# Two of five score spreads in fp32r halves, two more unread products, and a different instruction order in a graph attention kernel

## The chip, the cores and the metric

One Trainium2 chip, all 8 cores, each with its own eighth of the batch and no exchange between them. The metric is the device time of one execution in microseconds, that of the slowest core. Lower is better.

## The reference

x is [128 graphs, 64 nodes, 256 features], adj is 64 x 64. A two-layer graph attention network with a feed-forward block, a residual and two layer norms:

```python
def _gat_heads(x, adj, W, a):
    Wh = jnp.einsum('bnf,hfo->bhno', x, W)
    f1 = jnp.einsum('bhno,ho->bhn', Wh, a[:, :O])
    f2 = jnp.einsum('bhno,ho->bhn', Wh, a[:, O:])
    e = f1[:, :, :, None] + f2[:, :, None, :]
    e = jnp.where(e > 0, e, LEAKY_ALPHA * e)
    e = jnp.where(adj[None, None] > 0, e, NEG_INF)
    attn = jax.nn.softmax(e, axis=-1)
    return jnp.einsum('bhnm,bhmo->bhno', attn, Wh)
...
h = jax.nn.elu(_gat_heads(enc_inputs, adj, W_heads, a_heads))      # 4 heads
out = jax.nn.elu(_gat_heads(h, adj, W_out[None], a_out[None])[:, 0])
y = jnp.maximum(out @ w1 + b1, 0.0) @ w2 + b2 + out
...
return _layernorm(x + layernorm(y) * ln_gamma + ln_beta)
```

## The kernel before

A core has 16 graphs, that is 8 tiles of 128 rows (two graphs each) in 4 chunks of two tiles. Everything sits in SBUF; the loads (9 MB) go out on SyncE's queue in a fixed order.

**First attention layer.** `score_terms` multiplies a chunk by weights folded with a (8 columns for a tile: f1 and f2 of 4 heads) into PSUM; `f_copy` brings them to `f12`. Scores are made by unit: units 0 and 1 are one tile each, units 2, 3 and 4 two tiles (512 score columns). `score_spread(u)` on TensorE adds up in PSUM the mask (a bf16 product) and f2 spread along the rows: VectorE or GpSimd first multiplies an identity by f2 (`diag`, 128 x 512; GpSimd for units 3 and 4 in `spread_late_f2`, VectorE for the others in `spread_f2`), and a product with `block_ones` sums it. That product is in full fp32. Then softmax in pieces (`scores_1`, `shift_1`, `exp_1`, `softmax_1`), a transpose (`att_transpose`), and a copy into the operand form.

Chunk 0 is projected first and then attended (`first_product`, `first_attend`, fp32 for the latter). Chunks 1 to 3 are attended first (`attend`, giving Y), then multiplied by the head weights (`head_high`, `head_low`). Large products run in fp32r: an operand is split in a high part (rounded to fp32r, by ScalarE) and a low part (the rest, by VectorE or GpSimd), and high x high, high x low and low x high are added: `x_high`/`x_low`, `w_high`/`w_low`, `wo_high`/`wo_low`, `y_high`/`y_low`, `h_high`/`h_low`.

**Second layer.** `project_high`/`project_low` with W_out, scores of runs of tiles (`score_spread_2` and on), `attend_2`, ELU, `ffn_in`, `relu`, `ffn_out`, then the two norms on VectorE with powers on GpSimd (`stats_1`, `gamma_1`, `residual_1`, `stats_2`, `norm_2`), run after run; runs 0 to 2 are two tiles, 3 and 4 one.

**What sets the order.** Each engine's program is a list of such calls written out by hand (the blocks `sp`, `pool`, `act`, `dve`, `pe`). An engine works its list in order, and each call begins with the semaphore waits that it needs. On TensorE also stand `warm_early` (line 1298) and `warm_scores` (line 1304), products of `block_ones` with itself whose results nobody reads.

Names in the rows: `diag` and `e_all` are the spread f2 and the scores, `f` is `f12`, `att1T` the first layer's attention transposed, `place_Wo` also the projected rows, `place_xT` also the ELU result turned, `place_Wot` also the sum before the first norm, `xr` the residual rows and the output, `rs` a power. Calls and lines that the prediction follows: `score_terms` 1077, `score_spread` 1105, 1108, 1110, `att_transpose` 1118, `first_product` 1133 to 1135, `first_attend` 1148, `attend` 1162, `head_low` 1181, `project_low` 1206, `spread_late_f2` 310, `x_low` 304, `shift_1` 768, `y_low` 808, `o_finish` 859, `gamma_1` 912, `norm_2` 935.

Of the kernel before, what the change touches and what calls it, by code (L numbers as in the profile page):

```python
# [5 lines left out]
F32 = mybir.dt.float32  # L6
# [7 lines left out]
P = 128  # L14
# [8 lines left out]
POOL_SPREADS, POOL_SHIFTS = (3, 4), (3,)  # L23
F1_ON_PE = (0, 1)
# [7 lines left out]
def build(nc, x_nodes, x_cols, x_rows, W_first, W, W_last_t, W_out, W_out_t, w12, a_rows, rows3, out):  # L32
# [11 lines left out]
    with ExitStack() as ctx:  # L44
# [51 lines left out]
        nmx1, z1 = (sb(n, [TILES * HD]) for n in ("nmx1", "z1"))  # L96
        att1T = sb("att1T", [2 * T, HD, P], F32R)
# [46 lines left out]
        scaled = sem("scaled")  # L144
# [92 lines left out]
        def _(sp):  # L237
# [36 lines left out]
        def _(pool):  # L274
# [80 lines left out]
            w_low(1)  # L355
            zeros()
            w_low(2)
            w_low(3)
            wo_low(0)
            spread_late_f2(3)  # L360
            wo_low(1)
            wo_low(2)
            x_low(1)
            wo_low(3)
# [3 lines left out]
            less_max(3)  # L368
            x_low(2)
            spread_late_f2(4)  # L370
            h_low(0, 3)
            add_beta()
# [5 lines left out]
            x_low(3)  # L378
            h_low(2, 0)
            h_low(2, 1)  # L380
            h_low(2, 2)
            inverse_1(0)
            h_low(2, 3)
            add_b2(1)
            inverse_2(0)
            h_low(3, 0)
            h_low(3, 1)
# [12 lines left out]
        def _(act):  # L400
# [173 lines left out]
            score_weights_copy()  # L574
            w_high(2)
            wo_high(0)
            xw_copy(0)
            w_high(3)
            scores_low(0)
            xw_copy(1)  # L580
            scores_low(1)
            exp_1(0)
            exp_1(1)
            wo_high(1)
            wo_high(2)
            pt_copy()
            xw_copy(2)
# [3 lines left out]
            wo_high(3)  # L591
            h_exps(0, 0)
            h_ramp(0, 0)
            h_exps(0, 1)
            h_exps(0, 2)
            h_ramp(0, 1)
            pt_high(2)
            h_exps(0, 3)
            h_high(0, 0)
            h_ramp(0, 2)  # L600
            h_high(0, 1)
            wo_columns_high()
            h_ramp(0, 3)
            y_high(1, 0)
            h_high(0, 2)
            x_high(2)
            y_high(1, 1)
            h_high(0, 3)
            exp_1(3)
            h_exps(1, 0)  # L610
            h_exps(1, 1)
            h_ramp(1, 0)
            h_ramp(1, 1)
            x_high(3)
            pt_high(3)
            h_exps(1, 2)
            h_exps(1, 3)
            h_ramp(1, 2)
            w_copy(0, 1)
            h_ramp(1, 3)  # L620
            y_high(2, 0)
            w_copy(0, 0)
            h_high(1, 0)
            h_high(1, 1)
            h_high(1, 2)
            y_high(2, 1)
            exp_2(0)
            h_high(1, 3)
            h_exps(2, 0)
            pt2_copy(0)  # L630
# [3 lines left out]
            h_exps(2, 2)  # L634
            h_ramp(2, 0)
            ot_copy(0)
            h_ramp(2, 1)
            pt_high(4)
            h_ramp(2, 2)
            w_copy(1, 0)  # L640
            relu(0)
            h_exps(2, 3)
            h_high(2, 0)
            h_high(2, 1)
            h_ramp(2, 3)
            w_copy(1, 1)
            h_high(2, 2)
            y_high(3, 0)
            h_high(2, 3)
            exp_2(1)  # L650
            y_high(3, 1)
            pt2_copy(1)
            o_exps(1)
            w_copy(2, 1)
            h_exps(3, 0)
            w_copy(2, 0)
            h_ramp(3, 0)
            ot_copy(1)
            h_high(3, 0)
            h_exps(3, 1)  # L660
            exp_2(2)
            h_ramp(3, 1)
            h_exps(3, 2)
            relu(1)
            h_high(3, 1)
            h_exps(3, 3)
            h_ramp(3, 2)
            h_ramp(3, 3)
            h_high(3, 2)
            pt2_copy(2)  # L670
            h_high(3, 3)
            o_exps(2)
# [884 lines left out]
```

## Time and profile before

| | |
|---|---|
| runs | 115.55, 115.0, 115.4 us, median 115.4 |
| the profiled execution | 115.73 us |
| its slowest core (6) from first to last instruction | 114.0 us |
| all cores, same execution | 112.3 to 114.0 us |
| TensorE busy on core 6 | 102.7 us, 90% of the span |
| VectorE, ScalarE, GpSimd busy | 82.9, 74.3, 60.0 us |
| loaded from HBM | 8.04 MB, nearly all in the first 30 us |

The span is that of one core's instructions; the execution's own time lies 1.73 us above it (start and end of the program). A busy TensorE is not TensorE at its peak: a matmul's shown duration has its latency in it, and what it costs in a dense stretch is the step to the next one's end, which the chain of waits shows.

### The profile page before, as it was taken

Reading aid. Unit: us, or ns where it says so; the run is one execution under the profiler, and the core shown is the slowest. Engines: PE = TensorE matmul, PEld = TensorE weight load, DVE = VectorE, ACT = ScalarE, POOL = GpSimd, SP = SyncE. Lnnn points to the kernel's source line nnn. Section 1 sums busy time; section 2 is a strip of 40 time slices with the busy share of each in tenths; the row PEclk is TensorE's granted clock in tenths of the full one; section 3 lists DMA queues with packets and bytes.
Section 4 is the critical chain, followed back from the end, with each engine's and each line's share of the span. In section 5 each row is a group of like instructions: output and inputs, shape, how many; then the busy total and the mean of one; then the engine's idle time right before and its main releaser. Section 6 shows DMA issues by size and latency. Waiting matters only on the chain.

```text
span 114.0 us, 2146 instructions; the slowest of 8 cores (112.3 to 114.0 us)
## 1 busy us (share of the span) xinstructions
PE 102.7 (90%) x754; PEld 96.5 (85%) x754; DVE 82.9 (73%) x227; ACT 74.3 (65%) x156; POOL 60.0 (53%) x54
## 2 busy tenths in 40 slices
PE   5999999999999899999999999999999998979100
PEld 5989788999899899899999899999999997869000
DVE  3677656986779796479696739968646968787990
ACT  4422189688999389898657894927899739285000
POOL 4409853009997799969349066513715900222440
PEclk9999958999999999999999999999999999999985
DMA  3799899998000000000000000000000200020005
GB/s 84 178 315 311 273 362 303 333 353 308 12 6 0 0 3 0 0 6 0 0 0 0 6 0 0 0 0 6 3 0 0 92 0 12 2 90 0 0 0 184
DMA packets 3195, 9.23 MB, mean 81 GB/s; under 512 B 360, under 2 KB 624, under 8 KB 2800
## 3 DMA queue, kind: packets, MB, share of 16 engines
q1 hardware_dynamic: 3168, 9.08, 24.8%
q8 instruction: 6, 0.10, 0.4%
q14 instruction: 5, 0.04, 0.2%
q10 hardware_dynamic: 16, 0.01, 0.0%
HBM read 8.04 MB, written 1.05 MB: 80 GB/s over the span
## 4 chain that ended last, share of the span: by engine, by line
PE 76%; DVE 13%; ACT 4%; issue 3%; DVEq 0%
PE ps L1206 6%; PE ps L1201 6%; PE ps L1200 6%; PE ps L1181 5%; PE ps L1291 5%; PE ps L1174 4%; PE ps L1173 4%; PE ps L1162 4%; PE ps L1110 4%; PE ps L1148 3%; PE ps L1276 3%; PE ps L1298 3%; PE ps L1087 3%; DVE Y_lo L808 2%; PE ps L1133 2%
## 5 line engine op out<-in xcount | busy, mean ns | idle before, releaser
L324 POOL TENSOR_TENSOR h_lo<-h_full,h_hi 128x512 fp32r<-128x512 f32 x16 | 21.0, 1326 | 9.2 <-ACT h_hi L404 9.0
L1200 PE MATMUL ps<-Wo_hi,h_hi 128*128 128x258 f32 x64 | 16.9, 291 | 0.0
L1201 PE MATMUL ps<-Wo_lo,h_hi 128*128 128x258 f32 x64 | 16.3, 283 | 0.0
L813 DVE SCALAR_TENSOR_TENSOR h_full<-h_full,ps 128x512 f32<-128x512 f32 x16 | 10.9, 686 | 6.3 <-ACT h_full L489 6.1
L1173 PE MATMUL ps<-Y_hi,W_hi 128*128 128x256 f32 x48 | 12.6, 293 | 0.0
L1200 PEld LDWEIGHTS ps<-Wo_hi,h_hi 128*128 128x128 f32 x64 | 12.1, 189 | 0.0
L1201 PEld LDWEIGHTS ps<-Wo_lo,h_hi 128*128 128x128 f32 x64 | 12.1, 189 | 0.0
L1174 PE MATMUL ps<-Y_hi,W_lo 128*128 128x256 f32 x48 | 12.1, 282 | 0.0
L1206 PE MATMUL ps<-Wo_hi,h_lo 128*128 128x258 f32 x64 | 11.4, 285 | 0.0
L484 ACT ACTIVATE h_full<-ps 128x512 f32<-128x512 f32 x16 | 9.5, 594 | 2.8 <-PE ps L1181 2.1
L489 ACT ACTIVATE h_full<-h_full,ones 128x512 f32<-128x512 f32 x16 | 11.2, 716 | 0.0
L404 ACT ACTIVATE h_hi<-h_full 128x512 fp32r<-128x512 f32 x16 | 9.7, 627 | 0.3
L350 POOL TENSOR_TENSOR rs<-ve,half 128x2 f32<-128x2 f32 (+1 forms) x5 | 3.5, 698 | 11.0 <-DVE ve L887 10.9
L1206 PEld LDWEIGHTS ps<-Wo_hi,h_lo 128*128 128x128 f32 x64 | 9.2, 189 | 0.0
L1174 PEld LDWEIGHTS ps<-Y_hi,W_lo 128*128 128x128 f32 x48 | 9.1, 190 | 0.1
L1173 PEld LDWEIGHTS ps<-Y_hi,W_hi 128*128 128x128 f32 x48 | 9.1, 190 | 0.1
L292 POOL TENSOR_TENSOR W_lo<-place_W,W_hi 128x512 fp32r<-128x512 f32 x4 | 5.1, 1276 | 7.4 <-ACT W_hi L404 7.4
L1276 PE MATMUL ps<-place_xT,w_sb 128*128 128x256 f32 (+1 forms) x40 | 7.9, 342 | 0.7 <-DVE place_xT L859 0.7
L1181 PE MATMUL ps<-Y_lo,W_hi 128*128 128x256 f32 x48 | 8.2, 293 | 0.3 <-DVE Y_lo L808 0.3
L1291 PE MATMUL ps<-w_sb,place_W 128*128 128x256 f32 x32 | 7.9, 379 | 0.0
L808 DVE TENSOR_TENSOR Y_lo<-ps,Y_hi 128x1024 fp32r<-128x1024 f32 x6 | 7.3, 1222 | 0.7 <-ACT Y_hi L404 0.7
L304 POOL TENSOR_TENSOR x_lo<-place_x,x_hi 128x1024 fp32r<-128x1024 f32 x3 | 7.6, 2543 | 0.0
(147 smaller groups left out, 291.7 us busy)
## 6 DMA issues: line engine op xcount, KB each, us to landing
place_x<-in_x_nodes SPq DMA_DIRECT2D x3, 512.0 KB, 15.7
place_xT<-in_x_cols SPq DMA_DIRECT2D x4, 256.0 KB, 9.9
place_Wo<-in_W_out SPq DMA_DIRECT2D x1, 1024.0 KB, 10.3
place_Wot<-in_W_out_t SPq DMA_DIRECT2D x1, 1024.0 KB, 14.7
xr<-in_x_rows SPq DMA_DIRECT2D x1, 1024.0 KB, 20.7
place_W<-in_W SPq DMA_DIRECT2D x3, 256.0 KB, 6.6
out<-xr SPq DMA_DIRECT2D x3, 256.0 KB, 2.0
w_sb<-in_w SPq DMA_DIRECT2D x1, 512.0 KB, 18.1
```

The lines of the kernel that those rows point to most:

```text
L324: g_.tensor_sub(h_lo[:, h], h_full[:, h], h_hi[:, h].bitcast(F32)).then_inc(h_lo_s, 1)
L404: return s_.activation(dst, src, ACT.Copy)
L489: s_.activation(h_full[:, h], h_full[:, h], ACT.Relu, bias=ones[:, 0:1], scale=-1.0).then_inc(h_min, 1)
L813: v_.scalar_tensor_tensor(h_full[:, h], h_full[:, h], -1.0, ps[:, h], ALU.mult, ALU.max).then_inc(h_elu, 1)
L1173: mm(place, W_hi[:, h, ft, o], Y_hi[:, ft, h], start=ft == 0 and ot == 0, stop=False)
L1174: mm(place, W_lo[:, h, ft, o], Y_hi[:, ft, h], start=False, stop=False)
L1181: ins = mm(place, W_hi[:, h, ft, o], Y_lo[:, ft, h], start=False, stop=ot == OT - 1 and ft == FT - 1)
L1200: mm(place, h_hi[:, h, n], Wo_hi[:, h * OT + i], start=h == 0 and i == 0, stop=False)
L1201: mm(place, h_hi[:, h, n], Wo_lo[:, h * OT + i], start=False, stop=False)
L1206: ins = mm(ps[:, 4 + t, 0:WC], h_lo[:, h, n], Wo_hi[:, h * OT + i], start=False, stop=h == HD - 1 and i == OT - 1)
L1276: ins = mm(ps[:, RUN_BANKS[j], ft * n:(ft + 1) * n], w1_sb[:, ot, ft * P:(ft + 1) * P], oT[:, r, ot], start=ot == 0, stop=ot == OT - 1)
L1291: ins = mm(place, h1[:, t, ft], w2_sb[:, ft], start=ft == 0 and j not in TURNED, stop=ft == FT - 1)
```

## The change

1. **Spread by halves.** For units 3 and 4, f2 is split in a part rounded to fp32r and the rest, and `block_ones` gets an fp32r copy (`split_f2` on VectorE, three instructions behind `f_copy(2)`). GpSimd makes two spread identities in place of one, `diag_hi` and `diag_lo`, both fp32r, and TensorE two fp32r products in place of one fp32 product. The two places are shared by units 3 and 4, so unit 4's waits for `score_spread(3)`; before, it waited for `score_spread(2)`.
2. **Two more unread products** on TensorE: one between `score_terms(0)` and `score_terms(1)`, one behind the latter.
3. **Loads.** The last head's weights and chunks 1 and 2 of x (as columns) come ahead of W_out; the first five loads keep their places; chunk 3 of x moves ahead of W_out transposed.
4. **Order.** The lists of all four compute engines are written anew. No call is dropped, and beside those of 1 and 2 none is added.

```diff
             load_w(2)
+            load_w(3)
             load_xt(1)
+            load_xt(2)
             sp.dma_start(Wo_raw, W_out).then_inc(s_wo, 16)
-            load_w(3)
             load_x(1)
-            load_xt(2)
+            load_xt(3)
             sp.dma_start(Wot_sb, W_out_t).then_inc(s_wot, 16)
-            load_xt(3)
...
             def spread_late_f2(u):
                 pool.wait_ge(f_out, min(UNITS[u][0] // T + 1, len(TERM_COPIES)))
-                pool.wait_ge(s_done, u - 1)
-                g_.tensor_mul(*spread_operands(u)).then_inc(diag_ready[1], 1)
+                pool.wait_ge(f2_lo_s, 1)
+                pool.wait_ge(s_done, u)
+                i = UNITS[u][0] - 2 * T
+                for half, place in ((f2_hi.bitcast(F32), diag_hi), (f2_lo, diag_lo)):
+                    f2 = half[:, i:i + T].rearrange("p t h -> p (t h)").unsqueeze(2).broadcast_to([P, J, N])
+                    last = g_.tensor_mul(place.rearrange("p (j m) -> p j m", m=N), ident64.unsqueeze(1).broadcast_to([P, J, N]), f2)
+                last.then_inc(diag_ready[1], 1)
...
+            def split_f2():
+                dve.wait_ge(f_out, len(TERM_COPIES))
+                dve.wait_ge(s_const_v, 2)
+                v_.tensor_copy(block_ones_r, block_ones)
+                v_.tensor_copy(f2_hi, f12[:, 2 * T:, :, 1]).then_inc(f2_hi_s, 1)
+                dve.wait_ge(f2_hi_s, 1)
+                v_.tensor_sub(f2_lo, f12[:, 2 * T:, :, 1], f2_hi.bitcast(F32)).then_inc(f2_lo_s, 1)
...
+                if u in HALF_SPREADS:
+                    mm(place, block_ones_r, diag_hi, start=False, stop=False)
+                    mm(place, block_ones_r, diag_lo, start=False, stop=True).then_inc(s_done, 1)
+                    return
                 mm(place, block_ones, diag[:, u % 2, 0:place.shape[1]], start=False, stop=True).then_inc(s_done, 1)
```

**TensorE, from the first score terms to the third group** (L1077 is `score_terms`, L1105, L1108 and L1110 `score_spread`, L1133 the first line of `first_product`). Before:

```order
L1077 MATMUL ps<-score_w,place_xT 128x8 [waits load_xt0,scorew_last_out,scorew_out]
L1077 MATMUL ps<-score_w,place_xT 128x8 [waits load_xt1]
L1105 MATMUL ps<-mask_b,ident_b 128x256 [waits mask,const_v]
L1108 MATMUL ps<-f,ident 128x256 [waits f_out]
L1110 MATMUL ps<-diag,block_ones 128x256 [waits diag_ready_v]
L1133 MATMUL ps<-W_hi,xT_hi 128x256 [waits scorew_out,xt0_lo,wsplit_lo]
```

Now (the same calls are L1097, L1125, L1128, L1134 and L1157; L1322 and L1328 are the unread products):

```order
L1097 MATMUL ps<-score_w,place_xT 128x8 [waits load_xt0,scorew_last_out,scorew_out]
L1322 MATMUL ps<-block_ones 128x128 [waits const_v]
L1097 MATMUL ps<-score_w,place_xT 128x8 [waits load_xt1]
L1328 MATMUL ps<-block_ones 128x128 [waits const_v]
L1125 MATMUL ps<-mask_b,ident_b 128x256 [waits mask,const_v]
L1128 MATMUL ps<-f,ident 128x256 [waits f_out]
L1134 MATMUL ps<-diag,block_ones 128x256 [waits diag_ready_v]
L1097 MATMUL ps<-score_w,place_xT 128x8 [waits load_xt2]
L1157 MATMUL ps<-W_hi,xT_hi 128x256 [waits scorew_out,xt0_lo,wsplit_lo]
```

The terms of chunk 2 moved from behind unit 2's spread to ahead of `first_product(2)`, and those of chunk 3 (waiting for its load) from among the `first_attend` calls to right behind `first_product(2)`, ahead of unit 2's spread and both first transposes.

**GpSimd, around the third unit's spread** (L297 is `wo_low`, L310 the spread, L304 `x_low`, L324 `h_low`). Before:

```order
L297 TENSOR_TENSOR Wo_lo<-place_Wo,Wo_hi 128x2x256 [waits wosplit_hi]
L310 TENSOR_TENSOR diag<-ident,f 128x512 [waits s_done,f_out]
L297 TENSOR_TENSOR Wo_lo<-place_Wo,Wo_hi 128x2x256 [waits wosplit_hi] x2
L304 TENSOR_TENSOR x_lo<-place_x,x_hi 128x1024 [waits xsplit_hi]
L324 TENSOR_TENSOR h_lo<-h_full,h_hi 128x512 [waits h_hi_s] x3
```

Now (L301, L319, L308 and L334):

```order
L301 TENSOR_TENSOR Wo_lo<-place_Wo,Wo_hi 128x2x256 [waits wosplit_hi] x2
L319 TENSOR_TENSOR diag_hi<-ident,f_hi 128x512 [waits s_done,f2_lo,f_out]
L319 TENSOR_TENSOR diag_lo<-ident,f_lo 128x512
L308 TENSOR_TENSOR x_lo<-place_x,x_hi 128x1024 [waits xsplit_hi]
L334 TENSOR_TENSOR h_lo<-h_full,h_hi 128x512 [waits h_hi_s] x3
```

One `wo_low` moved ahead of the spread and one behind `x_low(1)`; between the spread's first instruction and the end of `x_low(1)` stand two products and no `wo_low`, where one product and two `wo_low` stood.

**VectorE, near the end** (L887 ends `stats_1(2)`, L859 is `o_finish`, L912 `gamma_1(2)`, L922 `residual_1(2)`). Before, with the pair of `norm_2(1)` (L935) standing ahead of `stats_1(2)`:

```order
L887 TENSOR_SCALAR ve<-mv 128x2 [waits ln1_2]
L859 SCALAR_TENSOR_TENSOR place_xT<-place_xT,ps 128x256 [waits turned_ramp]
L912 SCALAR_TENSOR_TENSOR place_Wot<-ps,mv,rows_sb 128x256 [waits ln1_2]
L859 SCALAR_TENSOR_TENSOR place_xT<-place_xT,ps 128x256 [waits turned_ramp]
L922 SCALAR_TENSOR_TENSOR xr<-place_Wot,rs,xr 128x256 [waits xb_done,inv1_done,ln1_2]
```

Now (L906, L931, L878, L941; `norm_2` is L954):

```order
L906 TENSOR_SCALAR ve<-mv 128x2 [waits ln1_2]
L931 SCALAR_TENSOR_TENSOR place_Wot<-ps,mv,rows_sb 128x256 [waits ln1_2]
L878 SCALAR_TENSOR_TENSOR place_xT<-place_xT,ps 128x256 [waits turned_ramp] x2
L941 SCALAR_TENSOR_TENSOR xr<-place_Wot,rs,xr 128x256 [waits xb_done,inv1_done,ln1_2]
L906 TENSOR_SCALAR ve<-mv 128x2 [waits ln2_2]
L954 TENSOR_SCALAR xr<-xr,mv,rs 128x256 [waits inv2_done]
```

`gamma_1(2)` moved ahead of both `o_finish` calls, and `norm_2(1)` behind `stats_2(2)`.

## Rows read from the trace of the kernel before

**Rows 1.** The page: busy time by engine, and TensorE in 40 slices.
```profile
PE 102.7 (90%) x754; PEld 96.5 (85%) x754; DVE 82.9 (73%) x227; ACT 74.3 (65%) x156; POOL 60.0 (53%) x54
PE   5999999999999899999999999999999998979100
```
**Rows 2.** Spans and clock of the cores.
```profile
core 5: 113.7 us, clock 0.981
core 6: 114.0 us, clock 0.968
```
**Rows 3.** The chain of waits, core 6: start us, us, what.
```profile
5.98 0.22 PE ps L1298 x2
...
24.28 0.79 PE ps L1077 x8
29.58 0.21 PE ps L1105
29.79 0.86 PE ps L1110 x2
...
37.00 0.57 issue
...
42.88 0.47 PE ps L1181 x4
...
47.64 0.86 PE ps L1110 x2
```
**Rows 4.** Busy time and clock on core 6 in two stretches of 3.3 us.
```profile
11.40:14.70 3.30, 3.05 (x24) 2.49 (x23) 1.99 (x4) 0.85 (x2) 2.28 (x3) 0.97 0.89 274
14.80:18.10 3.30, 3.30 (x14) 2.92 (x14) 2.38 (x6) 2.85 (x10) 2.41 (x2) 0.52 1.03 345
```
**Rows 5.** TensorE's waits, core 5 (in total, times, longest, us).
```profile
PE ps L1118 <- DVE e_all L787: 0.4, 1, 0.4
PE ps L1148 <- issue: 0.2, 1, 0.2
```
**Rows 6.** TensorE in order of time, core 5: start us, us.
```profile
12.71 1.84 PE L1077 MATMUL ps<-score_w,place_xT 128*128 128x8 f32 x16
```
**Rows 7.** The same, core 6.
```profile
11.37 1.84 PE L1077 MATMUL ps<-score_w,place_xT 128*128 128x8 f32 x16
...
14.02 0.76 PE L1110 MATMUL ps<-diag,block_ones 128*128 128x256 f32 x2 [0.25 <-DVE diag L749]
```
**Rows 8.** Groups by form, core 6: count, busy us, mean ns, idle before.
```profile
L703 DVE CAST ident_b<-ident 128x128 bf16<-128x128 f32 x1 | 0.2, 219 | 0.0
L741 DVE COPY f<-ps 128x16 f32<-128x16 f32 x2 | 0.3, 167 | 1.7 <-PE ps L1077 1.7
```
**Rows 9.** GpSimd in order of time, core 6: start us, us.
```profile
25.38 1.05 POOL L310 TENSOR_TENSOR diag<-ident,f 128x512 f32<-128x512 f32 x1 [7.36 <-DVE f L741]
26.38 2.76 POOL L297 TENSOR_TENSOR Wo_lo<-place_Wo,Wo_hi 128x512 fp32r<-128x512 f32 x2
41.09 1.50 POOL L310 TENSOR_TENSOR diag<-ident,f 128x512 f32<-128x512 f32 x1
```
**Rows 10.** VectorE's line 768, core 6: duration ns min/median/max.
```profile
L768 DVE SCALAR_TENSOR_TENSOR e_all<-e_all x3: 685/693/1627, 21.5 to 53.2; 128x512 f32<-128x512 f32 x3
```
**Rows 11.** Issue to landing: chunk 2 of x (issued 5.27), W_out transposed (6.05).
```profile
DMA to landing us min/median/max: 13.0/13.0/13.0
DMA to landing us min/median/max: 14.7/14.7/14.7
```
**Rows 12.** VectorE in order of time near the end, core 6.
```profile
100.02 0.17 DVE L887 TENSOR_SCALAR ve<-mv 128x2 f32<-128x2 f32 x1
100.58 0.42 DVE L859 SCALAR_TENSOR_TENSOR place_xT<-place_xT,ps 128x256 f32<-128x256 f32 x1 [0.40 <-ACT place_xT L542]
100.92 0.87 DVE L912 SCALAR_TENSOR_TENSOR place_Wot<-ps,mv,rows_sb 128x256 f32<-128x256 f32 x2
104.69 0.43 DVE L877 BATCH_NORM_STATS2 st<-ps 128x6 f32<-128x256 f32 x1 [0.50 <-issue]
```

More of the change, by code:

```diff
@@ L23 @@
 POOL_SPREADS, POOL_SHIFTS = (3, 4), (3,)
+HALF_SPREADS = (3, 4)
 F1_ON_PE = (0, 1)
@@ L355, in _ @@
             w_low(1)
+            w_low(2)
             zeros()
-            w_low(2)
             w_low(3)
             wo_low(0)
+            wo_low(1)
             spread_late_f2(3)
-            wo_low(1)
+            x_low(1)
             wo_low(2)
-            x_low(1)
-            wo_low(3)
             h_low(0, 0)
@@ L368, in _ @@
             less_max(3)
+            wo_low(3)
+            h_low(0, 3)
             x_low(2)
             spread_late_f2(4)
-            h_low(0, 3)
-            add_beta()
+            x_low(3)
             h_low(1, 0)
@@ L377, in _ @@
             add_b2(0)
-            x_low(3)
+            add_beta()
             h_low(2, 0)
@@ L949, in _ @@
             f_copy(1)
+            shift_1(0)
             spread_f2(2)
-            shift_1(0)
             shift_1(1)
             softmax_1(0)
+            softmax_1(1)
             scores_1(2)
-            softmax_1(1)
+            pt_copy()
             shift_1(2)
-            pt_copy()
             f_copy(2)
+            split_f2()
             softmax_1(2)
@@ L995, in _ @@
             gamma_1(0)
+            residual_1(0)
             sums_2(1)
-            y_low(3, 1)
-            residual_1(0)
+            stats_2(0)
+            h_finish(3, 0)
             o_finish(1)
-            stats_2(0)
             spread_g2(2)
-            h_finish(3, 0)
+            h_finish(3, 1)
             scores_2(2)
+            h_finish(3, 2)
             sums_2(2)
-            h_finish(3, 1)
-            h_finish(3, 2)
+            add_out(1)
+            h_finish(3, 3)
+            stats_1(1)
             norm_2(0)
-            h_finish(3, 3)
-            add_out(1)
-            stats_1(1)
+            o_finish(2)
+            spread_g2(3)
+            scores_2(3)
             gamma_1(1)
-            spread_g2(3)
-            o_finish(2)
-            scores_2(3)
-            residual_1(1)
             spread_g2(4)
             sums_2(3)
+            residual_1(1)
             scores_2(4)
+            sums_2(4)
             stats_2(1)
-            sums_2(4)
-            norm_2(1)
             stats_1(2)
+            gamma_1(2)
             o_finish(3)
-            gamma_1(2)
             o_finish(4)
@@ L1027, in _ @@
             stats_2(2)
+            norm_2(1)
             stats_1(3)
@@ L1392, in _ @@
             project_high(0, 0, 3)
-            project_low(0, 0, 2)
             attend(2, 0, 0)
-            project_high(0, 0, 2)
+            project_high(0, 1, 3)
+            attend(2, 1, 0)
+            project_low(0, 1, 3)
+            attend(2, 0, 1)
+            project_high(0, 0, 1)
             project_low(0, 0, 3)
-            attend(2, 1, 0)
+            attend(2, 1, 1)
             score_spread(4)
-            attend(2, 0, 1)
-            attend(2, 1, 1)
+            head_high(2, 0, 0)
@@ L1441, in _ @@
+            attend(3, 0, 1)
+            project_low(2, 1, 0)
+            ffn_out(0)
+            attend(3, 1, 1)
+            project_low(2, 1, 1)
+            head_high(3, 0, 0)
+            project_low(2, 1, 2)
+            score_spread_2(1)
+            head_high(3, 1, 0)
+            project_high(2, 1, 1)
+            head_high(3, 0, 1)
+            head_low(3, 0)
+            head_high(3, 1, 1)
+            head_low(3, 1)
             project_high(2, 1, 2)
-            project_low(2, 1, 1)
@@ L1443, in _ @@
-            score_spread_2(1)
-            attend(3, 1, 1)
-            project_high(2, 0, 0)
             project_low(2, 0, 0)
+            project_high(2, 0, 2)
+            att2_transpose(1)
+            head_high(3, 3, 0)
+            project_high(2, 0, 3)
+            head_high(3, 2, 0)
+            project_low(2, 0, 1)
+            project_low(2, 0, 2)
+            head_high(3, 2, 1)
+            attend_2(1)
+            head_high(3, 3, 1)
             project_high(2, 0, 1)
             project_high(2, 1, 3)
-            project_high(2, 0, 2)
```

273 lines of the change are left out of this document (129 added, 144 removed).

## The prediction

> **What bounds the kernel now.** The page first: TensorE is busy at 90% or more in 33 of the 40 slices, from about 3 us to 97 us; no other engine passes 73% [rows 1]. So up to about 96 us the time is TensorE's work plus the few places where it stands still, and behind that comes a tail in which VectorE alone works through the norms. Then the cores: the metric follows the slowest, which is core 6 here, 0.3 us above core 5; the eight span 112.3 to 114.0 us [rows 2]. Their order comes from the first 25 us. Core 6 alone runs a stretch at half clock: 0.97 granted up to 14.7 us, 0.52 (mostly the 1.2 GHz level) from 14.8 to 18.1 [rows 4]. Before that fell, TensorE had worked through the eight-column score terms and stood 0.25 us waiting for VectorE's spread [rows 7]. Core 5 has no such stretch but waits 0.4 us for the scaled scores of unit 0 and 0.2 us at `first_attend` [rows 5]. In the middle there is one stop on core 6's chain worth naming, 0.57 us at 37 us, ahead of the second `y_low` [rows 3]. The sum is made for the profiled execution, 115.73 us; the median of the runs shown, 115.4, is 0.33 below it.
>
> **The change, part by part.**
>
> *Spread by halves.* A 512-column product in fp32 costs 0.86 us in the dense stream (units 3 and 4 have one each, the row at 29.79 stands for both) [rows 3]. An fp32r product of that width is not in the trace. Bounds: the bf16 mask product of the same width, 0.21 us (29.58), and twice a 256-column fp32r product, a quarter of 0.47, so 0.24 us [rows 3]. I take 0.22, near the row of equal width. Two units, each 0.86 - 0.44: **-0.84 us**, on TensorE's path, between -0.76 and -0.88.
>
> *Two unread products.* One costs 0.22 us in the dense stream [rows 3], two **+0.44 us**. They stand where core 6 waited 0.25 us for the spread [rows 7] (mask and f1 products done, first `diag` not), so on such a core 0.2 is hidden; on core 5, without that wait, nothing is. I take the full price, with 0.2 as the other end.
>
> *The clock.* If the two products, and a spread that finds GpSimd at memsets and not at `w_low(2)`, keep core 6 at full clock, what is regained is only what makes core 6 the slowest: 0.3 us, since core 5 then sets the time [rows 2]. **-0.3**. Other end: some core has such a stretch anyway, 0.
>
> *Core 5's early waits.* Chunk 3's terms (8 products, 0.9 us) now stand ahead of the first transpose, and ScalarE reads unit 0's scores without standing first in front of the W_out load. Both waits, 0.6 us together [rows 5], should go. But VectorE's copy of unit 1's attention now comes ahead of `shift_1(2)`, and `split_f2` behind it: one cast of 128 x 128, near 0.22, and two instructions of 16 columns, near 0.17 each, so 0.56 us [rows 8] ahead of `softmax_1(2)`, on which transpose 2 and the first `attend` wait. I give back 0.4 of the 0.6: **-0.2**. Ends: -0.6 (nothing waits for it) and +0.4 (all of the copy and split reach the path).
>
> *GpSimd.* Two spreads become four products: 1.05 us alone, 1.50 beside VectorE [rows 9], so +1.1 to +1.5 for each unit. Unit 3: before, its identity was done at 26.4 and used at 29.8 [rows 3], 3.4 us of cover. Now one more product and one `wo_low` (half of 2.76) are in front of the use: 2.4 to 2.9. That fits. `x_low(1)` has between it and the spread's start one product more and two `wo_low` fewer, so it is about 1.5 us earlier. Unit 4: done at 42.6 (41.09 + 1.50 [rows 9]) and used at 47.6 [rows 3], after the product of 4.60 us that adds beta; that one is now far behind it. If unit 4's cover were gone, its wait would delay TensorE by at most one product, 1.5. The wait for `score_spread(3)` costs nothing, it lies 10 us back. **0**.
>
> *Loads.* Chunk 2 of x landed at 18.3 us with 3.6 MB in front and with it, W_out transposed at 20.7 with 4.6 MB [rows 11]. Chunk 3 now has 3.9 MB, so about 18.9. Its terms came at 24.3 us before [rows 3]; now, from the first terms at 11.4 [rows 7], three groups of terms at 0.9, the fillers' 0.44, two spreads at 1.0 and twelve products at 0.12 put them at 18.0 on core 6, and at 19.3 on core 5, whose first terms start 1.3 us later [rows 6]. No wait on core 5; on core 6 up to 1.0 us, which it has in hand once its half clock is gone. W_out transposed lands 0.6 us later and is used later. **0** for the slowest core.
>
> *The tail.* `gamma_1(2)` now runs at 100.19 to 101.06, where `o_finish(3)` began at 100.58 [rows 12]; so `ffn_in(3)` starts 0.43 us later and, since both `o_finish` calls follow at once, `ffn_in(4)` and `ffn_out` 0.2 us. `norm_2(1)`, moved behind `stats_2(2)`, fills a wait that VectorE had there (104.2 to 104.7) and ends at about the time when the later `ffn_out(3)` lands. **+0.2**, at most +0.5 if both shifts add up.
>
> **Sum:** -0.84 + 0.44 - 0.3 - 0.2 + 0.2 = -0.7 us: 115.0 for the profiled execution, **114.7 us** for the median.
>
> **The rivals.**
>
> *A. The early gain is eaten by VectorE's chain; no change.* `y_low(1,0)` now stands behind `shift_1(3)`, and all `head_high` of the first half wait for it. For: `shift_1(3)`'s first step takes up to 1.6 us [rows 10], and ScalarE's list up to the first Y copy is as long as before. Against: the second `y_low` follows at once, so the 0.57 us stop of before [rows 3] can go. If 0.7 us more than that stop remains, 115.4. Chance 0.24.
>
> *B. Chunk 3's load; slower.* TensorE reaches its terms with nothing landed, stands 1.0 us, and has then small products, a gap and small products in a row: what core 6 had before its half clock [rows 4, 7]. A stretch like core 6's costs 1.7 us (3.4 us at about half speed). Waits cover part. With the 0.3 not regained, 1.0 for the load and 0.5 of the stretch on top, 114.7 + 1.8 = 116.5. It decides if chunk 3 lands over 0.7 us behind its turn on a core that is late as well. For: they come six microseconds earlier than before, the load only 2.5 (it was behind 4.9 MB). Against: the late cores reach them after 19 us. Chance 0.14.
>
> *C. VectorE beside a GpSimd with more to do.* `shift_1`'s step takes 0.69 us alone and up to 1.63 in the same form [rows 10]: it is held while GpSimd works. Four products where two were can hold VectorE twice more, 0.9 us each, near `softmax_1(2)` and near unit 4: half of it on the path gives 114.7 + 0.9 = 115.6. Chance 0.10. The Trainium skill (SBUF — State Buffer, section "SBUF: two separate sides") says that a VectorE instruction with two SBUF inputs and a GpSimd instruction that reads SBUF lock each other out for a whole instruction. By that rule every such meeting costs a full instruction; the trace agrees, 1.63 against 0.69 being one whole hold.
>
> *D. All of it shows.* Both early waits gone for good (0.4 more), the fillers hidden (0.2), the stop at 37 us gone (0.3): 113.8. Chance 0.12.
>
> That the change doesn't do what it says can be left aside for the spreads (fp32r tiles on both sides); for the unread products it is part of A and B. The Trainium skill (TensorE: Matmul & The Clock Gate, section "What's actually happening") says that the low clock is the default and activity lifts it. By that rule the unread products serve the clock and pay where it would fall; seven cores of eight here held it without them, so they pay on one and cost on the rest, which is why I count both.
>
> **How the numbers follow.** The forecast has 0.40, its own range 114.2 to 115.3; A 0.24, B 0.14, C 0.10, D 0.12. The range 113.6 to 116.0 leaves out B and a part of D's ends. A change of 0.5% (0.6 us) is about what a measurement of this kernel can tell from none: faster means under 114.8. Of the forecast 0.3 of its 0.40 lies there, with D and a little of A and C: 0.46 faster. Same takes the rest of the forecast, most of A, and half of C: 0.33. Slower, over 116.0: B, and the upper ends of A and C: 0.21.
>
> **What would show it.** Units 3 and 4's spread on the chain at about 0.43 us each in place of 0.86; near-full clock on all cores from 11 to 22 us; no wait of TensorE for unit 0's transpose; its stop near 37 us still there, for `y_low(1,0)`; `ffn_in(3)` starting behind a VectorE that is still at `gamma_1(2)`. It is wrong if TensorE waits for chunk 3's load, if a new stop of over 0.7 us stands between 28 and 40 us, or if TensorE's middle (40 to 95 us) is no longer dense.

## The result, and the profile after

The changed kernel takes **116.2 us** (median of 20 runs, 115.45 to 119.8 us); the kernel before took 115.3 in the same rounds (20 runs). The ratio is 1.0076, 95% interval 1.0053 to 1.0099: slower by 0.9 us, where 114.7 was forecast, and outside the range of 113.6 to 116.0. (0.8% is well clear of the interval, but small.) Executions in which the cores of one half of the chip ran at a lower clock than the other are left out of all ratios, and two experiments (e5, e6) have none for that reason; the profiled execution of the changed kernel had such a stretch on core 6, so the rows come from the other cores, mostly core 3.

The spans of the changed kernel, to be read against [rows 2] and the 112.3 to 114.0 us of before:

```profile
core 3: 113.1 us, clock 0.982
core 5: 114.0 us, clock 0.973
core 7: 112.9 us, clock 0.980
```

The chain of waits, core 3 (start us, us, what):

```profile
15.19 0.39 ACT e_all L441
...
16.10 0.30 issue
16.40 1.50 DVE diag L768
...
20.49 0.44 DVE e_all L806
20.97 0.44 PE ps L1142 x2
...
29.43 0.24 PE ps L1125
29.67 0.24 PE ps L1131
29.90 0.23 PE ps L1132
30.14 0.34 PE ps L1107 x4
30.48 0.29 issue
30.77 0.71 PE ps L1186 x4
```

Two things are to be seen. The spread by halves is what it was said to be: 0.24 and 0.23 us (L1131, L1132) where one product took 0.86 [rows 3]. And the chain leaves TensorE twice. At 15.2 us it goes through ScalarE and VectorE for 5.8 us, with one row of 1.50 us in it, VectorE's spread of unit 2; at its end stand the transposes of unit 1 (L1142). Those of unit 0 started without a wait; TensorE on core 3:

```profile
20.17 0.38 PE L1142 MATMUL ps<-ident,e_all 128*128 128x128 f32 x2
20.97 0.44 PE L1142 MATMUL ps<-ident,e_all 128*128 128x128 f32 x2 [0.42 <-DVE e_all L806]
```

At 30.5 us the first `attend` (L1186) waits 0.3 us.

GpSimd at the same two places, core 3 in order of time (start us, us, and in brackets the idle time before it and what ended it):

```profile
16.17 1.18 POOL L301 TENSOR_TENSOR Wo_lo<-place_Wo,Wo_hi 128x512 fp32r<-128x512 f32 x1 [1.64 <-ACT Wo_hi L414]
...
25.85 1.04 POOL L319 TENSOR_TENSOR diag_hi<-ident,f_hi 128x512 fp32r<-128x512 f32 x1 [3.78 <-DVE f L751]
26.85 1.49 POOL L319 TENSOR_TENSOR diag_lo<-ident,f_lo 128x512 fp32r<-128x512 f32 x1
28.30 2.37 POOL L308 TENSOR_TENSOR x_lo<-place_x,x_hi 128x1024 fp32r<-128x1024 f32 x1
```

The spread at 16.40 starts inside the W_out product at 16.17 and takes 1.50 us where [rows 10] and the trace of e6 below have 0.69 for this width. Such an instruction is called held in what follows: part of its duration is a wait for the other engine. On core 7 the W_out product starts only at 17.30, and the spread takes 0.68. The low part of x (28.30 + 2.37) ends at 30.67, 0.1 us ahead of the `attend` that reads it. VectorE on the same core:

```profile
24.96 0.19 DVE L751 COPY f<-ps 128x32 f32<-128x32 f32 x1
...
25.53 0.17 DVE L761 TENSOR_TENSOR f_lo<-f,f_hi 128x16 f32<-128x16 f32 x1
...
26.59 0.85 DVE L806 TENSOR_TENSOR e_all<-e_all,z 128x512 f32<-128x512 f32 x1
```

and the kernel before, core 3, VectorE and then GpSimd:

```profile
24.05 0.19 DVE L741 COPY f<-ps 128x32 f32<-128x32 f32 x1
```
```profile
24.32 1.05 POOL L310 TENSOR_TENSOR diag<-ident,f 128x512 f32<-128x512 f32 x1 [6.01 <-DVE f L741]
...
28.06 2.36 POOL L304 TENSOR_TENSOR x_lo<-place_x,x_hi 128x1024 fp32r<-128x1024 f32 x1
```

TensorE's waits on core 3 of the changed kernel (total, times, longest), where [rows 5] stood before:

```profile
PE ps L1300 <- DVE place_xT L878: 1.3, 1, 1.3
PE ps L1142 <- DVE e_all L806: 0.4, 1, 0.4
PE ps L1186 <- issue: 0.3, 1, 0.3
```

L1300 is `ffn_in(3)`, and waited 0.7 us before. To see where the time went on all cores, the time that TensorE lost was added up from the trace: for each product the time since the end of the one before it, less what a product of that line and width takes when the stream is dense. Such a loss is 0.1 to 0.4 us above the wait that the profile shows for the same product, since it is counted to that product's end. Medians over the undisturbed cores (all but core 6) of one profiled execution of each kernel, in us, by stretch of the span:

```
                      4-16  16-24 24-36 36-50 50-90 90-end | dense work | span
before                1.36  0.72  0.69  0.53  0.28  2.29   |  96.2      | 113.1
changed               1.70  0.92  0.92  0.28  0.36  2.70   |  95.7      | 113.5
```

The work fell by 0.5 (halves -0.8, unread products +0.4, the rest is how a dense product is measured); the losses grew by 1.0. That is 0.4 us more on a core. The first column is the least sure: single undisturbed cores of one execution lie about 1 us apart in it (1.0 to 2.2 before), and its size depends on what is taken for dense. The other part of the 0.9 is in the slowest core: in the timed runs a granted clock of 0.970 or less stands on 19 of 152 core executions of the changed kernel, and on 14 of 680 of the kernel before (all rounds together; from 1 of 120 to 7 of 144 by round). Such a run takes 116.5 us (12 runs), one without 115.7 (7 runs).

### The profile page after: what moved, and what is told of

It is laid out like the page before. It is cut to its first block, busy times and chain, and to the rows that moved or that the text cites. A ratio compares the mean times of both kernels' runs of the same rounds, so it can differ in the third digit from the quotient of the medians.

```text
span 118.0 us, 2160 instructions; the slowest of 8 cores (112.9 to 118.0 us)
## 1 busy us (share of the span) xinstructions
PE 105.7 (90%) x758; PEld 100.0 (85%) x758; DVE 83.5 (71%) x230; ACT 74.6 (63%) x156; POOL 61.9 (52%) x56
## 4 chain that ended last, share of the span: by engine, by line
PE 74%; DVE 12%; DMA 7%; issue 3%; ACT 1%; SPq 1%; DVEq 0%
DMA W_last_t_sb<-in_W_last_t 7%; PE ps L1224 7%; PE ps L1230 7%; PE ps L1225 7%; PE ps L1186 5%; PE ps L1197 5%; PE ps L1205 5%; PE ps L1198 5%; PE ps L1097 4%; PE ps L1172 3%; PE ps L1315 3%; PE ps L1300 3%; PE ps L1107 2%; DVE st L896 2%; DVE xr L941 2%
## 5 line engine op out<-in xcount | busy, mean ns | idle before, releaser
L334 POOL TENSOR_TENSOR h_lo<-h_full,h_hi 128x512 fp32r<-128x512 f32 x16 | 21.0, 1327 | 10.6 <-ACT h_hi L414 10.4
L301 POOL TENSOR_TENSOR Wo_lo<-place_Wo,Wo_hi 128x512 fp32r<-128x512 f32 x4 | 4.8, 1189 | 8.0 <-ACT Wo_hi L414 8.0
L1300 PE MATMUL ps<-place_xT,w_sb 128*128 128x256 f32 (+1 forms) x40 | 7.8, 341 | 1.3 <-DVE place_xT L878 1.3
```

What stands on the lines that cost most here:

```text
L334: g_.tensor_sub(h_lo[:, h], h_full[:, h], h_hi[:, h].bitcast(F32)).then_inc(h_lo_s, 1)
L1300: ins = mm(ps[:, RUN_BANKS[j], ft * n:(ft + 1) * n], w1_sb[:, ot, ft * P:(ft + 1) * P], oT[:, r, ot], start=ot == 0, stop=ot == OT - 1)
```

## The experiments

**Parts alone.** Theory 1 was that the halves pay and the new order loses; theory 2 that the halves' extra work on GpSimd and VectorE eats them; theory 3 that the unread products are hidden.

*e1: halves alone, in the old order.*

```
             f_copy(2)
+            split_f2()
             softmax_1(2)
```

(Beside this call: `split_f2` itself, the two fp32r products and GpSimd's four, as in the change.)

> The kernel before with the spread by halves alone: the split behind the last copy of the terms, GpSimd's four products where its two stood, every order and load as before, no added unread product. Theory 1 (the halves pay, the new order loses): 0.4 us less for each of the two units on TensorE's chain, so 114.5 us, ratio 0.993. Theory 2 (the halves' price on GpSimd and VectorE eats them): the first low part of x, behind two more products on GpSimd, comes late and the first attend waits 0.5 us or more; 115.3, ratio 1.000.

118.4 us, ratio 1.0258 (1.0225 to 1.0292): 3 us slower. Neither number, but theory 2's mechanism, and more of it. GpSimd, core 0:

```profile
25.12 1.04 POOL L318 TENSOR_TENSOR diag_hi<-ident,f_hi 128x512 fp32r<-128x512 f32 x1 [6.64 <-DVE f_lo L760]
26.12 1.49 POOL L318 TENSOR_TENSOR diag_lo<-ident,f_lo 128x512 fp32r<-128x512 f32 x1
27.58 2.33 POOL L300 TENSOR_TENSOR Wo_lo<-place_Wo,Wo_hi 128x512 fp32r<-128x512 f32 x2
29.86 2.36 POOL L307 TENSOR_TENSOR x_lo<-place_x,x_hi 128x1024 fp32r<-128x1024 f32 x1
```

TensorE waits 1.5 us at the first `attend` (1.9 as a loss), and behind it the clock falls on six cores of eight; cores 4 and 5 wait as long and keep 1.00. Core 0 (us, TensorE busy, clock, DMA share, GB/s):

```profile
30.00:34.00 4.00, 2.54 (x16) 0.69 0.02 4
34.00:38.00 4.00, 4.00 (x20) 0.50 0.00 0
38.00:42.00 4.00, 4.00 (x35) 0.95 0.00 0
```

So four products on GpSimd instead of two can't stay in the old list. The halves need a new order there.

*e2: changed kernel without the unread products.*

```
             score_terms(0)
-            warm_early(1)
             score_terms(1)
-            warm_scores(1)
```

> The changed kernel without its two added unread products, the rest of it as it is. Theory 1 (they cost their 0.44 us and no more): 115.8 us, ratio to before 1.004. Theory 3 (they are covered by the wait for the spread): 116.2, ratio 1.008. If they hold the clock on some core: 116.5 or more, with more cores of a clock under 0.97 than the changed kernel has.

1.0023 (0.9983 to 1.0062), against 1.0076 (1.0053 to 1.0099): they cost about 0.5 us here, which is theory 1's size, though the two intervals overlap. Up to 1.2 us of a new wait appears (core 4), which they had covered on some cores:

```profile
PE ps L1097 <- DMA place_xT<-in_x_cols: 1.2, 1, 1.2
```

*e3 and e4: the new order with fp32 spreads, with and without the unread products.* The diff is the spread of before in `spread_late_f2` and no `split_f2`.

> The changed kernel with fp32 spreads for units 3 and 4 (no split, two products on GpSimd): its order, loads and unread products stay. Theory 1: the halves' 0.8 us are lost again, 117.0 us, ratio 1.015, and the stop at the first attend near 31 us (0.53 us) shrinks but is not gone. Theory 2: the first low part of x comes 1.2 us earlier, that stop is gone, 116.2 or less, ratio 1.007 or less.

> Only the new order and loads: the changed kernel with fp32 spreads and without the two added unread products. Theory 1 (the order is what loses): 116.5 us, ratio 1.011: waits of 0.6 us at the double transpose near 21 us, 0.3 us more ahead of the last ffn_in, 0.3 to 0.5 at the first attend. Theory 2: 115.7, ratio 1.003.

122.7 us (1.0626) and 121.8 (1.0568): 5 us beyond either theory. The trace of e4 shows one instruction, core 0; it takes 2.54 to 2.57 us on every core:

```profile
26.19 2.56 DVE L800 TENSOR_TENSOR e_all<-e_all,z 128x512 f32<-128x512 f32 x1
```
```profile
24.84 1.05 POOL L314 TENSOR_TENSOR diag<-ident,f 128x512 f32<-128x512 f32 x1 [3.47 <-DVE f L745]
25.84 2.36 POOL L308 TENSOR_TENSOR x_lo<-place_x,x_hi 128x1024 fp32r<-128x1024 f32 x1
```
```profile
26.00:30.00 4.00, 2.41 (x22) 0.95 0.61 212
30.00:34.00 4.00, 3.76 (x14) 0.50 0.00 0
34.00:38.00 4.00, 4.00 (x19) 0.50 0.02 4
```

With one product in the spread, the low part of x starts at 25.84, just ahead of the softmax multiply of unit 2, which needs about 0.7 us and takes 2.56. TensorE waits 1.6 us for it on core 0 and then runs at half clock for 10 us. Four more cores fall behind such a wait. Core 3 waits 1.5 us and keeps the clock, and its span is 114.5 us where core 0 has 119.3:

```profile
30.00:34.00 4.00, 4.00 (x32) 1.00 0.00 2
```

In the changed kernel the split delays GpSimd so that the multiply (26.59) starts 0.26 us ahead of the second product (26.85). As written, the new order does without this hold only with the halves in it.

**Taking the terms away.** Next, each suspected term of the changed kernel.

*e5: the pair in the tail.*

```
-            gamma_1(2)
             o_finish(3)
+            gamma_1(2)
             o_finish(4)
```

> The changed kernel with one pair of VectorE's tail turned back: the last-but-one o_finish ahead of gamma_1(2). Theory 1 (the tail of the new order costs 0.3 to 0.4 us because ffn_in(3) waits behind gamma_1(2)): TensorE's wait ahead of it falls from 1.5 to about 1.1 us, 115.8 us, ratio to before 1.004 or less. Rival (the wait moves to VectorE's norms, which all stand behind it anyway): 116.2, ratio 1.008.

*e6: unit 2's spread ahead of the shifts.*

```
+            spread_f2(2)
             shift_1(0)
-            spread_f2(2)
             shift_1(1)
```

> The changed kernel with spread_f2(2) ahead of shift_1(0), as before. Theory 1 (VectorE's spread, held by GpSimd's first W_out product for a whole 1.5 us between the two shifts, is what the double transpose near 21 us waits for, 0.64 us): the spread takes 0.7 us, the wait is 0.2 or less, 115.6 to 115.8, ratio 1.003 to 1.005. Rival (the spread only moves the hold onto the first shift, or the wait then stands at the next transpose or at chunk 3's terms): 116.2, ratio 1.008.

The traces answer here, by their undisturbed cores. In e5 the loss behind 90 us is 2.27 where it was 2.70, on every core, and the wait of `ffn_in(3)` for `place_xT` 0.7 (it was 1.3). In e6 the spread takes 0.69 again and the transposes no longer appear among the waits; the loss from 16 to 24 us is 0.39 where it was 0.92. The hold is not all of it: core 7 of the changed kernel had none and still waited 0.3 us at the transposes, since the spread, held or not, stands between the two shifts there. Unit 2's spread, core 3 of e6:

```profile
15.64 0.69 DVE L768 TENSOR_TENSOR diag<-ident,f 128x512 f32<-128x512 f32 x1 [1.19 <-PE ps L1134]
```

*e7: an earlier split.* `f_copy(2)` and `split_f2()` moved from behind `shift_1(2)` to behind `softmax_1(1)`.

> The changed kernel with the last copy of the terms and the split right behind unit 1's softmax instead of behind shift_1(2), 4 us earlier. GpSimd then makes unit 3's two products from 22 us on and the low part of x by 27. Theory 1 (the 0.5 us stop at the first attend is x's low part, late behind four products and a late split): the stop is gone, 115.7, ratio 1.004. Rival (VectorE's shift of unit 2, now 0.7 us later and beside GpSimd, holds transpose 2 instead): TensorE waits 0.5 us or more for transpose 2, 116.2 or more. If GpSimd's 2.4 us product falls on the softmax multiply of unit 2, 119 or more.

124.0 us, 1.0762 (1.0685 to 1.0840): the third case, on another instruction. The low part of x is early, and falls on unit 2's shift (core 4):

```profile
21.68 1.08 DVE L758 CAST block_ones_r<-block_ones 128x128 fp32r<-128x128 f32 x1
...
25.82 0.69 DVE L790 TENSOR_REDUCE nmx<-e_all 128x8 f32<-128x512 f32 x1
26.54 2.02 DVE L794 TENSOR_TENSOR e_all<-e_all,nmx 128x512 f32<-128x512 f32 x1
```
```profile
21.50 1.18 POOL L301 TENSOR_TENSOR Wo_lo<-place_Wo,Wo_hi 128x512 fp32r<-128x512 f32 x1 [3.51 <-ACT Wo_hi L414]
...
25.20 2.82 POOL L308 TENSOR_TENSOR x_lo<-place_x,x_hi 128x1024 fp32r<-128x1024 f32 x1
```

The shift ends at 28.56, 0.54 us behind the product of GpSimd that began before it (25.20 + 2.82 = 28.02); TensorE waits 2.1 to 2.3 us for transpose 2, and all eight cores run at half clock behind it. The cast, elsewhere 0.23 us, takes 1.08 beside a W_out product (21.50 to 22.68). The reduce between them, which reads one tensor, takes its 0.69 beside GpSimd.

*e8: halves in the old order, with GpSimd's list changed.*

```
             wo_low(0)
-            spread_late_f2(3)
             wo_low(1)
-            wo_low(2)
+            spread_late_f2(3)
             x_low(1)
+            wo_low(2)
             wo_low(3)
```

> The kernel before with the spread by halves, as in the first experiment, but with GpSimd's list changed: one W_out product ahead of unit 3's spread, then the low part of x, then the other two. Theory 1 (the 3 us that the halves alone cost came from the low part of x, 1.9 us late, and the low clock behind it): no wait at the first attend, no stretch at half clock near 34 us, 114.6 us, ratio 0.993. Rival (the halves cost something else on VectorE or GpSimd): 115.4 or more.

1.0149 (1.0082 to 1.0216). The first half of theory 1 holds: the loss from 24 to 36 us is 0.99 (it was 2.10 in e1) and no half clock follows there in the profiled execution. The rival holds as well: from 36 to 50 us the loss is 1.81. Core 3:

```profile
PE ps L1229 <- POOL h_lo L333: 0.6, 1, 0.6
PE ps L1204 <- DVE Y_lo L826: 0.6, 1, 0.6
```

The low part of the last head of chunk 0 (43.25 on GpSimd) stands behind unit 4's two products (40.79 and 42.25), and `y_low` behind a shift held for 1.89 us. The new order has `h_low(0,3)` ahead of the spread and loses 0.28 in that stretch.

**Putting it together.** *e9 is e5 and e6 at once.*

> The changed kernel with both turns of VectorE's list at once: spread_f2(2) ahead of the shifts, o_finish(3) ahead of gamma_1(2). The traces of the two alone give 0.5 to 0.6 us less at the transposes and 0.4 less in the tail. Theory 1 (the terms add up): 1.0 us under the changed kernel, 115.2 us, ratio to before 0.999. Rival (the time won at 21 us is lost again at the first attend, which waits for GpSimd): its stop grows from 0.5 to 1.0 us, 115.8, ratio 1.004.

0.9978 (0.9938 to 1.0018), 1.0% under the changed kernel: theory 1, and the stop at the first `attend` grew by 0.1 only. It is not told apart from the kernel before.

*e10: all fixes.* On top of e9:

```
             score_terms(0)
-            warm_early(1)
             score_terms(1)
-            warm_scores(1)
...
-            score_terms(3)
             score_spread(2)
+            score_terms(3)
...
             wo_column(6)
+            wo_column(7)
             attend(1, 0, 0)
-            wo_column(7)
```

and the cast of the block of ones out of `split_f2`, behind `f_copy(1)`.

> As the one above, and without the two added unread products (-0.44 us), chunk 3's terms behind unit 2's spread (so that TensorE does not wait for their load), the cast of the block of ones 8 us earlier (the split 0.2 us shorter) and the last W_out column ahead of the first attend (0.25 us of its wait filled). Theory 1: 0.44 + 0.4 less than the one above, 114.3 us, ratio 0.991, no wait for chunk 3's load and 0.1 to 0.3 us left of the stop at the first attend. Rival (without the unread products a core falls to half clock near 15 us, or the stop grows by what was won ahead of it): 115.2 or more, clocks under 0.97.

**114.5 us, ratio 0.9894 (0.9856 to 0.9933)**: faster than both. The kernel before took longer in these rounds (median 115.9, with 7 of 144 cores at a low clock, where the other rounds have 115.1 to 115.4), so the ratio flatters e10; its cores, 112.2 us on average where those of before have 113.1 with a clock above 0.970, give 0.9 us without it. No core waits at the `attend` any more. Five of eight still wait 0.2 to 0.6 us at the transposes; core 3 does not:

```profile
PE ps L1303 <- DVE place_xT L880: 0.7, 1, 0.7
PE ps L1160 <- DVE score_w L737: 0.3, 1, 0.3
```

*e11: the unread products in the kernel before.*

> The kernel before with the two unread products alone. Theory 1 (they cost most of their 0.44 us, as seven cores of eight hold the clock without them): 115.7 to 115.9 us, ratio 1.003 to 1.004. Rival (they keep the clock and pay): 115.2 or less, ratio under 0.999, no core under 0.97.

0.9980 (0.9947 to 1.0013): the rival's ratio and its sign, no core of 88 at 0.970 or less where the kernel before has 7 of 144 in the same rounds; theory 1's 1.003 lies outside the interval. But the time is not told apart from before's, and the median, 115.7, is theory 1's, in rounds in which before took 115.9. The cores do not get shorter (113.3 against 113.1): what the products seem to pay for is the slowest core's clock.

*e12: e4 with `wo_low(2)` ahead of `x_low(1)`.*

> The new order with fp32 spreads and without the unread products (the run that took 121.8 us), with one pair of GpSimd's list turned: the third W_out product ahead of the low part of x. Theory 1 (that run's 6 us come from GpSimd's 2.4 us product, which holds VectorE's softmax multiply of unit 2 for 2.56 us, and from the half clock behind TensorE's 1.8 us wait): the multiply takes 1.2 to 1.6 us, the wait for transpose 2 is under 1.0 us, no stretch at half clock follows, 116.5 us, ratio 1.010. Rival (the fp32 spreads themselves, or the order of the small products, bring the clock down): 119 or more.

1.0101 (1.0043 to 1.0159), theory 1's ratio, and 4.7 us under e4 by the medians. Core 3:

```profile
26.16 1.38 DVE L800 TENSOR_TENSOR e_all<-e_all,z 128x512 f32<-128x512 f32 x1
```
```profile
25.81 1.18 POOL L301 TENSOR_TENSOR Wo_lo<-place_Wo,Wo_hi 128x512 fp32r<-128x512 f32 x1
26.95 2.81 POOL L308 TENSOR_TENSOR x_lo<-place_x,x_hi 128x1024 fp32r<-128x1024 f32 x1
```

One pair of GpSimd's list is worth 5 us: the multiply is held by a product of 1.18 us instead of 2.36, the wait for transpose 2 is 0.4, and no clock falls behind it.

**One term back at a time, into e10.** e13 has the unread products, e14 the fp32 spreads (with `wo_low(2)` ahead of `x_low(1)`), e15 e5's pair undone, e16 e6's.

> The kernel with all fixes (114.5 us) and the two unread products back in it. Theory 1 (they cost their full 0.44 us wherever no wait is under them): 115.0 us, 0.4% over the kernel with all fixes, ratio to before 0.994. Rival (they are free, as in the kernel before, where they measured 0.998): 114.5, ratio 0.989 to 0.991.

> The kernel with all fixes, with the fp32 spreads of units 3 and 4 back (no split, two products on GpSimd) and one W_out product ahead of the low part of x, so that it does not fall on the softmax multiply. Theory 1 (in this order the halves bring the 0.7 to 0.8 us of TensorE that the chain shows): 115.3 us, ratio 0.998. Rival (part of that came from the order alone): 114.8, ratio 0.993.

> The kernel with all fixes, with gamma_1(2) ahead of o_finish(3) again, as in the changed kernel. Theory 1 (this one pair is worth the 0.4 us that TensorE's waits behind 90 us show): 114.95 us, 0.4% over the kernel with all fixes, ratio 0.993. Rival (the norms behind it absorb it): 114.5.

> The kernel with all fixes, with spread_f2(2) between the two shifts again, as in the changed kernel; chunk 3's terms and the spread's product now stand in another order ahead of the transposes. Theory 1 (the hold of 1.5 us delays the double transpose): a wait of 0.4 to 0.7 us near 20 us on every core, 115.0 to 115.1 us, ratio 0.994. Rival (on a late core, or with chunk 3's load as the later one, it is hidden): 114.6.

```
                      ratio to before, 95%       lost 16-24   24-36   90-end
e10 all fixes         0.9894 (0.9856-0.9933)     0.90         0.53    2.27
e13 + unread          0.9929 (0.9896-0.9962)     0.33         0.57    2.27
e14 + fp32 spreads    1.0016 (0.9982-1.0051)     0.33         0.86    2.27
e15 + new tail        0.9941 (0.9895-0.9987)     0.84         0.54    2.70
e16 + new spread      0.9939 (0.9897-0.9982)     0.93         0.55    2.27
```

e10 was timed in the rounds in which the kernel before took longer, e13 to e16 in others (before: median 115.1, 2 of 224 cores at a low clock). So the ratios must not be read against e10's: in microseconds, by the runs that count in the ratios, e10 takes 114.5, and e13, e15 and e16 take 114.5 to 114.6. The halves are the term that shows: e14 takes 115.6, 0.9% or about 1 us over e13 in the same rounds (e13 has the unread products beside), and its cores are 0.8 us longer than e13's, e15's and e16's (112.9 against 112.0 to 112.2). That is theory 1's 0.7 to 0.8 us. With fp32 spreads the loss from 24 to 36 us is 0.3 larger too; as the order of GpSimd was changed for it, not all of that is the halves. The unread products, the tail and the spread do not show in the time of a run; of the three only the tail's 0.43 us, seen in the losses of every core, is firm. In e16 the held spread did not lengthen the wait much; e10 has 0.90 there already, because without the unread products TensorE arrives earlier. The unread products cut that loss by 0.57 and cost 0.67 of work: nearly free there, while e2 had them at about full price.

**The clock.** *e17: chunk 3's terms behind unit 2's spread, e18: the old order of loads, each alone in the changed kernel, on another chip than e1 to e16.*

> The changed kernel with chunk 3's terms behind unit 2's spread, nothing else. Its timed runs showed a clock at or under 0.970 on 19 of 152 cores (the kernel before on 10 of 544, the kernel with all fixes on 0 of 48), and such cores take 1.2 us more. Theory (the eight small products of chunk 3 right behind those of chunk 2 and twelve others, some with a wait for the load, are what lets the clock fall): under 4 such cores in 96, 115.8 us, ratio to before 1.004. Rival (they have no part in it): about 1 core in 8 again, 116.1 us, ratio 1.007.

> The changed kernel with the loads in the order of before. Chunk 3's terms then wait for their load (landed near 21.5 us before, their turn is at 18.3): TensorE stands over 2.5 us there and falls to half clock behind it. Theory (the early load is needed for the early terms): 119 us or more, ratio 1.03 or more. Rival (the transposes' wait that follows hides it): under 117.5, and fewer cores with a low clock near 12 us because the fourth W matrix no longer comes ahead of chunk 1.

e17: 1.0037 (1.0006 to 1.0068), with the clock at 0.970 or less on 5 of 80 cores: between theory and rival; 5 of 80 and 19 of 152 can be the same. (The 10 of 544 in the expectation is 12 of 544 by the runs.) e18: 1.0673 (1.0610 to 1.0736), the size expected and the wrong reason. Chunk 3's load is not reached; TensorE waits 3.7 us ahead of the first terms, at 12 us. ScalarE, core 3:

```profile
14.84 0.63 ACT L414 ACTIVATE W_hi<-place_W 128x512 fp32r<-128x512 f32 x1 [4.06 <-DMA place_W<-in_W]
15.37 0.16 ACT L414 ACTIVATE score_w<-ps 128x4 f32<-128x4 f32 x1
```

The new list of ScalarE has the fourth W's high part ahead of the copy of the score weights, so a late fourth W holds the first terms. The early loads are a condition of the new order, and around the wait (2.5 to 3.8 us) all cores fall to half clock.

## Why the prediction was wrong

- *Halves, -0.84:* right. 0.47 a unit on the chain, -0.78 for both. It was not seen that the size depends on the list around it: the same edit is +3.0 us in the old order (e1) and about -1 in the best one (e13 against e14).
- *Two unread products, +0.44:* the size fits the changed kernel (e2, 0.5%, with overlapping intervals); nearly nothing where a wait follows (e11, e13).
- *The clock, -0.3:* wrong sign. Core 6's stretch of [rows 4] was no property of core 6: it comes to any core now and then, and in the changed kernel more often (19 of 152 against 14 of 680). It adds about 0.5 us to the median of a slowest-core metric. What makes it more frequent is **not settled**: e10 (0 of 48) and e13 (0 of 80) are free of it with all fixes in, e9 has 5 of 72 where the kernel before has 7 of 144 in the same rounds, e17 does not tell.
- *Core 5's early waits, -0.2:* this step failed. The two waits that it names did go. But what it gave back was counted ahead of `softmax_1(2)` only. The transposes of unit 1, which stood behind `first_product(3)` with 1.4 us of products in between, now stand right behind those of unit 0, and VectorE, which ended the first of the old waits by its `e_all` [rows 5], has unit 2's spread between the two shifts, taking 1.50 us beside GpSimd. So a new wait of 0.4 us stands there, for unit 1's softmax, on six of the seven undisturbed cores, and 0.3 on the seventh. Measured +0.2 as a median where -0.2 was forecast (e6: gone).
- *GpSimd, 0:* this step failed. "`x_low(1)` is about 1.5 us earlier" counted the instructions between the spread and `x_low(1)` and not when the spread starts. It starts 1.5 us later (25.85, against 24.32 on core 3 before). 0.9 of that is `f_copy(2)`, which stands behind `shift_1(2)` in both kernels and comes later with VectorE's list (24.96 against 24.05); the rest is the split behind it (done at 25.70). So `x_low(1)` starts 0.24 us later (28.30 against 28.06) instead of 1.5 earlier, and TensorE, with less in front of it, comes to the first `attend` 0.5 us earlier (30.48; before it began at 30.93 without a wait) and stands. +0.23 in the table.
- *Loads, 0:* right in the result (landed 16.7 to 18.4 us, estimated 18.9; core 7 alone stood, 0.3 us).
- *Tail, +0.2:* the mechanism was right, `ffn_in(3)` behind `gamma_1(2)`; the size is +0.41 (e5, e9 and e15 agree to 0.02).
- *The stop at 37 us:* expected to stay, and gone: -0.25. So the place that I made rival A of was the one that improved.
- *Rivals:* the time lies nearest to B's 116.5, but B's mechanism (chunk 3's load) is not in the changed kernel. C's mechanism, VectorE held by GpSimd, was right in kind; it had half of two holds of 0.9 us and a chance of 0.10. But its cause was to be GpSimd's added products, and what holds VectorE in the changed kernel is a W_out product that was there before, on unit 2's spread at 16 us. At `softmax_1(2)`, C's place, the changed kernel is spared by 0.3 us of timing, as e4 shows.
- *The signs:* the three that were to show the prediction wrong did not come (core 7's 0.3 us at the load apart; the largest new loss between 28 and 40 us is 0.5), and of those by which it would be right only the stop near 37 us failed on the undisturbed cores. The list had no place for unit 1's transposes, nor for the clock over many runs.

The sum with the measured terms: -0.8 + 0.4 + 0.3 (4 to 16 us: waits at the start that differ from core to core, and 0.1 beside each unread product) + 0.2 + 0.2 - 0.25 + 0.1 + 0.4 = +0.55, beside +0.4 in the spans; the slowest core's clock gives the rest.

## What to carry to other kernels

For each long GpSimd product, write down which VectorE instruction with two SBUF inputs it will fall on, before and after the edit: which of two products one multiply fell on was worth 5 us here (e4 against e12), by way of a TensorE wait and, on most cores, the low clock behind it. Price a moved instruction by its start time, worked out from the one that releases it, not by what stands between it and its neighbour. And where the metric is the slowest of eight cores, a stretch that hits one core in fifty before may hit one in eight after: read it from many runs, not from the core that had it once. Compare variants within the same rounds: the median of the kernel before went from 115.1 to 115.9 us here by round, without any change to it.

## What the runs showed of the hardware

- A GpSimd product that starts first holds a VectorE instruction with two SBUF inputs, which then ends about 0.5 us behind it: 2.56 us where 0.7 is needed (e4), 2.02 where 0.69 is (e7). A cast from SBUF to SBUF, with one input, took 1.08 instead of 0.23 (e7). Reduces of one SBUF tensor keep their 0.69. The Trainium skill (SBUF — State Buffer, section "SBUF: two separate sides") says that whichever of the two starts first has the shared ports for the whole instruction; the traces agree, and a meeting costs what is left of the first one, not always a whole instruction as the prediction had it; in the changed kernel the multiply that starts first (26.59) makes GpSimd's product take 1.49 instead of 1.04.
- TensorE's granted clock fell from 1.00 to 0.50 (the 1.2 GHz level), for 3 to 14 us, on all eight cores with a wait of 2.1 to 2.3 us (e7) and on all eight with 2.5 to 3.8 (e18). With waits of 1.5 to 1.7 us it fell on six of eight (e1) and seven of eight (e3, 1.5 to 1.6). With 1.1 to 1.4 us it fell on some cores (e12, core 1; e4, core 6) and not on others (e12, core 0; e2, core 4). And it fell on core 6 of the kernel before, whose longest wait there was 0.25 us [rows 4, 7]. So the length of one wait does not decide it, and these runs do not show what does. With the time at half clock, e4's wait of 1.6 us came to 4.7 us (against e12, which waits 0.4).
